# Wide attentions of an eight-layer kernel: values in the transposes' PSUM bank, and the small work of a unit placed in other steps

## What was changed

All of it is in `wide_attention`; the diff has no line in the gated attention.

1. In steps t = 0, 2 and 3 the values are written to bank 4, in step 1 to bank 0. Keys always go to bank 1 and queries to bank 0. The query's wait for the values' copy is left in step 1 only; in its place the turning of the next step's probabilities waits for that copy (in step 2 the wait stands where it stood, ahead of attend).
2. POOL spreads the high part of a context in step 3 and the low part in step 1 of the next unit, where both were in step 3. In attentions 0 and 1 its `rstd` moves from step 0 to step 3 of the unit before, ahead of that step's `scale_probs`. In attention 3 `finish`, `rstd` and the two halves of `add` get steps of their own.
3. VectorE takes the moments of a later group in step 2, behind `shift`, where it took them in step 0, ahead of `shift`. In attention 3 moments and `scale` move by a step or so.

```diff
     ps_t = c.ps[:, 4, :].rearrange("p (j q) -> p j q", q=P)
+    value_bank = lambda t: c.ps[:, 0 if t == 1 else 4, :]
     ps_o = c.ps[:, 5:7, 0:NJ * S].rearrange("p b (j q) -> p b j q", q=S)
     acc = c.ps[:, 7, :].rearrange("p (t c) -> p t c", c=D)
...
 
+    def has_third(it, u, last):
+        return not last and not (u == 1 and isinstance(it, int) and it == units // 2 - 2)
+
     def turns(u, t, last):
 
         return t == 1 and not last and (u == 0 or not null)
...
                     for t in range(TG):
                         un, n = Unit(it, u, passes), it * 8 + (4 * u + t)
                         end = last and u == 1
-                        if t == 2 and u == 0 and null and not last:
-                            split_rows(un.g + 1, 0)
+                        prior = not (isinstance(it, int) and it == 0)
+                        beyond = isinstance(it, int) and it >= c.ngroup - 2
+                        if null:
+                            if t == 2 and u == 0 and prior:
+                                finish(it - 1)
+                            if t == 2 and u == 0 and not last:
+                                split_rows(un.g + 1, 0)
+                            if u == 1 and t in (0, 2) and not beyond:
+                                norm.rstd(pool, it + 2, t // 2)
+                        elif t == 3 and has_third(it, u, last):
+                            norm.rstd(pool, un.k + 3)
                         if not (end and t == TG - 1):
                             scale_probs(n + 1, *one_on(un, t))
                         if t == 1 and not null and not last:
@@ -598,26 +613,24 @@
                         if t == 0 and not last:
                             pool.wait_ge(k_done, un.k * 4 + 4)
                             split(un.next().next())
+                        if t == 0 and not null and not prior and u == 0:
+                            norm.rstd(pool, 2)
+                        if t == 1 and not end and (prior or u):
+                            spread(un.next(), 1)
+                        if null and prior and u == 1:
+                            if t == 2:
+                                add(it - 1)
+                            if t == 3:
+                                add_rows(it - 1)
                         if t == 3 and not last:
                             pool.wait_ge(v_full, n + 1)
-                            spread(un.next().next(), 0), spread(un.next().next(), 1)
-                        if null:
-                            prior = not (isinstance(it, int) and it == 0)
-                            if prior and u == 0 and t == 1:
-                                finish(it - 1)
-                            if prior and u == 0 and t == 2:
-                                add(it - 1)
-                            if u == 1 and t < 2 and not (isinstance(it, int) and it >= c.ngroup - 2):
-                                norm.rstd(pool, it + 2, t)
-                        elif not last:
-                            if t == 0:
-                                norm.rstd(pool, un.k + 2)
-                            if t == 2:
-                                norm.bias(pool, un.k + 2)
+                            spread(un.next().next(), 0)
+                        if t == 2 and not null and not last:
+                            norm.bias(pool, un.k + 2)
 
             by_twos_and_last(pool, units // 2, body)
             if null:
-                finish(c.ngroup - 1), add(c.ngroup - 1)
+                finish(c.ngroup - 1), add(c.ngroup - 1), add_rows(c.ngroup - 1)
 
         @block.tensor
         def _(te):
...
@@ -751,6 +764,8 @@
                 end = last and u == 1
                 te.wait_ge(p_ready, n + 1)
                 need(te, pt_out, n)
+                if t != 2:
+                    te.wait_ge(v_done, n + 1)
                 if turns(u, t - 1, last):
                     te.wait_ge(ht_out, un.g + 2 if null else un.k + 3)
                 if null and t == 0 and u == 0:
@@ -765,7 +780,8 @@
                 elif not (isinstance(it, int) and it == 0):
                     project(n - 1, Unit(it - 1, 1, passes), TG - 1)
                 te.wait_ge(pt_out, n + 1)
-                te.wait_ge(v_done, n + 1)
+                if t == 2:
+                    te.wait_ge(v_done, n + 1)
                 if null and t == TG - 1 and un.p == 1:
                     te.wait_ge(r0_ready, un.g * 2 * TG + 2 * TG)
                     for tt in range(TG):
@@ -782,20 +798,25 @@
                 if turns(u, t, last):
                     turn(un.g + 1 if null else un.k + 2)
                 if not (end and t == TG - 1):
-                    if had_target(it, u, t, last):
-                        te.wait_ge(k_done, n + 6)
-                    value_job(*one_on(un, t), t % 2)
+                    if t == 1 and had_target(it, u, t, last):
+                        te.wait_ge(q_done, n + 6)
+                    if null and t == TG - 1 and un.p == 1:
+                        te.wait_ge(r0t_ready, un.g + 1)
+                    value_job(*one_on(un, t), value_bank(t))
                 if has_target(u, t, last):
                     target, j = target_of(un, t)
                     if had_target(it, u, t, last):
+                        te.wait_ge(k_done, n + 6)
+                    if t == 2:
+                        te.wait_ge(low, target.k + 1)
+                    key_job(target, j, 1)
+                    if t == 1:
+                        te.wait_ge(v_done, n + 2)
+                    elif had_target(it, u, t, last):
                         te.wait_ge(q_done, n + 6)
                     if t == 2:
-                        te.wait_ge(low, target.k + 1)
-                    key_job(target, j, 1 - t % 2)
-                    te.wait_ge(v_done, n + 2)
-                    if t == 2:
                         te.wait_ge(hq_low, target.g + 1)
-                    query_job(target, j, t % 2)
+                    query_job(target, j, 0)
                 if null_turns(u, t, last):
                     null_scores(un.g + 1, n + 3)
...
                             take_query(*((target_of(un, t - 1) if t else
                                           (Unit(it, 0, passes).next().next(), 1) if u else (Unit(it - 1, 1, passes).next().next(), 1))),
-                                       1 - t % 2)
+                                       0)
                         if null and t == TG - 1 and u == 1:
                             act.wait_ge(r_ready, un.g + 1)
                             A.activation(r0T[0:2 * HP, :], c.ps[0:2 * HP, 4, :], ACT.Copy).then_inc(r0t_ready, 1)
@@ -886,11 +907,11 @@
                         if turns(u, t, last):
                             take_hT(un.g + 1 if null else un.k + 2)
                         if not (end and t == TG - 1):
-                            take_values(n + 1, t + 1, t % 2)
+                            take_values(n + 1, t + 1, value_bank(t))
                         if turns(u, t, last) and not null:
                             rows_high(un.k + 2, u)
                         if has_target(u, t, last):
-                            take_key(*target_of(un, t), 1 - t % 2)
+                            take_key(*target_of(un, t), 1)
                         if null and t == 0 and u == 0 and not (isinstance(it, int) and it == 0):
                             act.wait_ge(acc_ready, un.g)
                             need(act, added, un.g - 1)
...
                                 add(it * 2)
                             elif not (isinstance(it, int) and it == 0):
                                 add(it * 2 - 1)
-                        if not null and not last and t == 0:
-                            norm.take_moments(ve, un.k + 2)
                         if t < 2 or not end:
                             if t == 2 and masked:
                                 mask_rows(un.next())
                             shift(n + 2, *two_on(un, t))
+                        if not null and isinstance(it, int) and it == 0 and u == 0 and t == 0:
+                            norm.take_moments(ve, 2)
+                        if not null and t == 2 and has_third(it, u, last):
+                            norm.take_moments(ve, un.k + 3)
                         if null:
                             prior = not (isinstance(it, int) and it == 0)
                             if prior and u == 0 and t == 1:
                                 finish_moments(it - 1)
                             if prior and u == 0 and t == 2:
                                 finish_scale(it - 1)
+                            if not beyond and u == 0 and t == 3:
+                                norm.take_moments(ve, it + 2)
                             if not beyond and u == 1 and t == 0:
                                 ve.wait_ge(ht_full, it + 2)
-                                norm.take_moments(ve, it + 2)
+                                norm.scale(ve, it + 2)
```

(20 more changed lines are left out.)

## The program it belongs to

```python
x = x + tanh(g_xattn[0]) * L0_xattn(_layernorm(x), ctx_768, mask0, W_q, W_k, W_v, W_o, b_o)   # 8 heads of 64
x = x + tanh(g_xattn[1]) * L1_xattn(_layernorm(x), ctx_768, Wq, Wk, Wv, Wo, bo)               # 8 heads of 64, no mask
x = x + tanh(g_xattn[3]) * L3_xattn(_layernorm(x), ctx_768, mask1, g_norm, null_kv, Wq, Wkv, Wout, g_out)  # 16 heads of 64

def attention(x, context):                  # context: 64 rows of 96 for each sequence
    q, k, v = heads(x @ Wq), heads(context @ Wk), heads(context @ Wv)
    attn = softmax(mask(q @ k.T * DIM_HEAD ** -0.5))
    return (attn @ v) @ Wo + bo
```

## The kernel as it stood

| what | value |
|---|---|
| median of 3 runs | 3243.49 us (3242.99 to 3244.15) |
| the profiled execution, its own time | 3244.79 us |
| its span in the trace | 3243.0 us |
| TensorE busy | 3020.5 us (93%) |
| VectorE busy | 2210.6 us (68%) |
| ScalarE busy | 1564.5 us (48%) |
| POOL busy | 1207.0 us (37%) |
| mean granted TensorE clock | 0.97 |

### Profiler output for the unedited kernel

The page is one execution under the profiler, slowest core; times in us unless marked ns, Lnnn a source line. Parts: engine busy times, 40 slices in busy tenths (PEclk is TensorE's granted clock), DMA queues, the critical chain, the costliest instruction groups (busy, mean ns, idle before and its releaser), DMA issues. The chain is left out here.

```text
span 3243.0 us, 90979 instructions
## 1 busy us (share of the span) xinstructions
PE 3020.5 (93%) x35250; PEld 2299.3 (71%) x35250; DVE 2210.6 (68%) x6052; ACT 1564.5 (48%) x2878; POOL 1207.0 (37%) x1408
## 2 busy tenths in 40 slices
PE   6999799999997999869997999999988999999978
PEld 5888645555455888746676888888877888888864
DVE  5777656666663555667787777777767777777765
ACT  4777411111113777546663333333326666666646
POOL 5666200000003677554440000000005676676653
PEclk9999899999998999989998999999999999999999
DMA  4100165666651000011101333333320000000001
GB/s 131 40 10 7 46 173 161 184 184 178 170 160 33 12 10 10 1 51 26 26 21 54 106 106 106 106 102 102 102 72 9 11 7 10 10 10 7 10 1 53
DMA packets 110919, 212.22 MB, mean 65 GB/s; under 512 B 18752, under 2 KB 30592, under 8 KB 110240
## 3 DMA queue, kind: packets, MB, share of 16 engines
q1 hardware_dynamic: 110240, 209.19, 22.1%
q10 hardware_dynamic: 512, 0.92, 0.1%
HBM read 198.50 MB, written 5.77 MB: 63 GB/s over the span
## 5 line engine op out<-in xcount | busy, mean ns | idle before, releaser
L342 PE MATMUL ps<-parts 128*128 128x512 f32 (+2 forms) x1568 | 641.9, 409 | 45.3 <-DVE parts L975 26.5
L343 PE MATMUL ps<-parts 128*128 128x512 f32 (+2 forms) x1568 | 565.6, 361 | 0.0
L344 PE MATMUL ps<-parts 128*128 128x512 f32 (+2 forms) x1568 | 564.4, 360 | 0.0
L312 POOL TENSOR_TENSOR rstd<-mv,eps 128x4 f32<-128x4 f32 x112 | 23.7, 211 | 1225.5 <-DVE mv L295 1225.5
L342 PEld LDWEIGHTS ps<-parts 128*128 128x128 f32 (+1 forms) x1568 | 299.3, 191 | 182.9 <-ACT work L817 99.8
L1886 ACT ACTIVATE work<-ps 128x512 f32<-128x512 f32 x272 | 162.4, 597 | 454.4 <-PE ps L344 454.2
L551 POOL TENSOR_TENSOR work<-work 128x512 f32<-128x512 f32 x256 | 267.0, 1043 | 195.0 <-DVE work L945 192.9
L344 PEld LDWEIGHTS ps<-parts 128*128 128x128 f32 (+1 forms) x1568 | 298.8, 191 | 47.0
L343 PEld LDWEIGHTS ps<-parts 128*128 128x128 f32 (+1 forms) x1568 | 301.2, 192 | 13.8
L1852 PEld LDWEIGHTS ps<-early,work 128*128 128x128 f32 x2176 | 281.7, 192 | 30.1 <-DVE work L1943 11.4
L1852 PE MATMUL ps<-early,work 128*128 128x128 f32 x2176 | 289.5, 276 | 8.1 <-DVE x L2050 8.1
(11 more groups left out here) (298 smaller groups left out, 6210.5 us busy)
## 6 DMA issues: line engine op xcount, KB each, us to landing
work<-gate_rows SPq DMA_DIRECT2D x128, 512.0 KB, 5.2
work<-expert_rows SPq DMA_DIRECT2D x512, 128.0 KB, 2.9
work<-gate_rows SPq DMA_DIRECT2D x128, 256.0 KB, 7.6
work<-in_ctxT SPq DMA_DIRECT2D x72, 192.0 KB, 2.4
out<-x SPq DMA_DIRECT2D x16, 256.0 KB, 2.3
work<-work SPq DMA_DIRECT2D x224, 16.0 KB
work<-work SPq DMA_DIRECT2D x16, 128.0 KB, 3.3
early<-in_l0f_w SPq DMA_DIRECT2D x1, 1536.0 KB, 7.8
```

The costliest lines, as they stand in the source:

```text
L342: T.matmul(out, lh, rh, start=True, stop=False)
L343: T.matmul(out, lh, rl, start=False, stop=False)
L344: return T.matmul(out, ll, rh, start=False, stop=True)
```

## Timing with the edit

Change in run time: -0.27%.

The changed kernel took 3237.26 us (median of 9 runs, 3232.81 to 3239.38), the kernel before 3245.54 us in the runs beside it (median of 9). The ratio is 0.9973, with a 95% interval of 0.9963 to 0.9983. By the medians that is 8.3 us faster, where 31 us were forecast, and outside the range of 3198 to 3234 us. The profiled execution took 3239.38 us, its span is 3237.4 us.

A forecast was written before the change was run, and what follows sets the result against it. TensorE's small gaps, and the softmax loop where it is as long as the step, were taken to set the end. Gains of 8 + 15 + 8 = 31 us from 3243.5 gave 3212; predicted 3213 us, range 3198 to 3234.

The forecast's parts named there:

- the sum: Whole kernel: gains of 8 us in attention 1, 15 in attention 0 and 8 in attention 3, together 31 us.
- POOL's spreading in its new step: Attention 3: spreading the work should end 10.1 us of waits for POOL, of which 4 us count as gain.
- The wait of the query for the values' copy: Wide attentions: the query's first matmul waits 0.15 us a step for the values' copy; goes in three steps of four.
- Attention 1 was to gain 8 us: Attention 1: 16 units x 3 x 0.15 = 7 us, and about 1 us from rows normalised sooner.
- Attention 0 was to gain 15 us: Attention 0: 7 us from the query's wait and 8 us from moving the moments to step 2.
- The delay of step 0: Attention 0: moments ahead of the mask make the exponential 0.87 us late, attend waits 0.48 us; 16 x 0.48 = 8 us.
- the softmax loop: Attention 3: attend, scores, softmax, copy, attend is as long as the step, so 4 of 14 us come through.
- The wait for the values' copy that the change puts ahead of the turning: Wide attentions: this wait comes over 0.6 us after the copy's end and should cost nothing.
- the strongest way to a slower kernel: POOL's normalising ahead of scaling probabilities: turning 0.6 us late in 64 units, 38 us lost against 20 gained, 3262 us.

The follow-up runs named there:

- the bank alone: The kernel before with only the values' bank and the TensorE and ScalarE waits belonging to it changed; 3238.5 us, ratio 0.9968.
- the new places alone: The kernel before with moments, rstd, scale, finish and add in their new steps, bank, waits and spreading as before; 3251.4 us, ratio 1.0009.
- the spreading alone: The kernel before with only POOL's spreading of the low part moved from step 3 to step 1; 3272.5 us, ratio 1.0071.

## Looking back

### Why the prediction was wrong

Terms: in each step TensorE turns the probabilities ("turning"), ScalarE copies them, TensorE multiplies them with the values ("attend"), makes scores, values, a key and a query block; a unit is four steps.

The forecast was 3213 us, 31 us gained; the measured gain is 8.3 us by the medians, so the direction was right and the size more than three times too large. The main cause is one operation that the sum did not hold: it counted POOL's spreading in its new step as a gain of some microseconds in attention 3, and put what it costs VectorE at nothing. The change moves POOL's spreading of a context's low part into step 1, where it closes a pause of POOL. In that pause VectorE made the mask rows of attention 0, in 0.29 us. Now POOL runs without a pause there, VectorE's `tensor_scalar` takes 2.65 us on the average, step 2's softmax is late, and TensorE stands 1.5 us in each unit. With nothing but that operation moved in the changed kernel, to behind the mask of the scores and two units ahead, it took 3216.7 us, 31 us under the kernel before by the medians and 26 us by the two spans: most or all of the forecast. With nothing but the spreading moved in the kernel before, that kernel took 0.71% longer, and attention 0 alone 17.4 us longer. With the spreading put back to its old step in the changed kernel, attention 0 became 17.3 us shorter; but attention 3 became 14 us longer, so the kernel took 3235.0 us, hardly less than the 3237.3 of the changed one.

The Trainium skill, in "SBUF — State Buffer", section "Who interferes with whom", says that a `tensor_scalar` of VectorE can run in a mode that takes the port pair shared with GpSimd, and that the one which starts first holds the pair for its whole instruction while the other is blocked. The traces agree that the operation is blocked: it takes 0.29 us where it starts in a pause of POOL, 2.55 us here. How long goes further than one instruction: it stayed blocked past the ends of two POOL instructions, and in one unit past three. Shown is that the operation waits for POOL; that the shared ports are the reason is what the page adds, and no run separated them from another cause.

Point by point:

- The wait of the query for the values' copy, 0.15 us in each step, was to go in three steps of four. Right: 53 of these waits in attention 0, from 60 to 340 us, became 13.
- Attention 1 was to gain 8 us, 7 from this wait and 1 from rows that are normalised sooner. Right in size, 8.3 us, but partly by luck, and the reason was only half told. With the bank alone it gained 0.0 us, with the new places alone 0.5 us, with both 8.3 us, whether the spreading stood in its old step or its new one. Each limit lay just behind the other: without the gap TensorE ran into rows that were not yet scaled, and with rows scaled sooner it still stood in the gap. A unit in the middle of the attention takes 20.50 us before, 20.39 with the bank alone, 20.41 with the places alone and 19.63 with both. Adding up single terms, as the sum did, does not show this. The luck: 0.87 us for a unit is more than the 0.5 us of the sum, and the first addition, which comes 1.2 us later behind the gated attention, and the last two units, which take 33.0 us instead of 31.2, give the surplus back.
- Attention 0 was to gain 15 us, 7 from the query's wait and 8 from the moments' new place. This is the step that failed: it lost 6.9 us. The delay of step 0 went, as forecast, but step 2 got a larger one from the mask's operation. From attend to attend that step takes 5.10 us before, 6.31 us in the changed kernel and 4.83 us with the mask's operation moved. Without the collision attention 0 gains 13.0 us. From addition to addition a unit then takes 19.66 us instead of 20.97, which is 1.3 us, more than the 0.93 us of the sum; the first units and the last two give some back.
- In attention 3 the softmax loop was to be as long as the step, so that of 14 us only 4 come through, and another 4 were to come from waits for POOL. The measured gain is 4.0 us with the last layer in it, not 8; from the first attend of the attention to its last it is 6.0 us (688.2 to 682.2 us), and the other 2 us were lost behind that. The loop was read rightly for a part of the steps: attend waits 0.15 to 0.17 us for the copy in three of eight steps (38 times from 2460 to 3100 us; the kernel before has none), and two of these three are now 4.95 us long. The turning waits for POOL no more (28 times and 9.9 us before, in 2460 to 3100 us). A part is taken back by VectorE's scaling of rows, which too meets POOL now, 0.58 and 0.46 us on the average instead of 0.34: behind it the subtraction is late, the null key's scores wait for it, and that step of each eight takes 6.11 us instead of 5.85. This was again a cost for VectorE that the sum had at nothing. Single terms do not add up here either: to the kernel before, the spreading alone added 10.7 us in this stretch and the new places alone 8.5, while all of the change took 4.0 away.
- The wait for the values' copy that the change puts ahead of the turning was to cost nothing. Right as long as a key and a query job follow the values. In the last two units none do, and there the turning waited 0.78 us twice: the last two units of attention 0 take 36.3 us with the bank alone, 36.0 us in the changed kernel, 34.3 us before. With the bank alone a lower granted clock has a part in it, 0.83 from 360 to 370 us against 1.00 before, so it stood at 1.2 GHz, the lower of its two levels, for a part of that stretch: behind waits of 1.28 and 0.78 us the turning at 365.4 us took 1.09 us instead of 0.60. How the 2 us divide between the two was not measured.
- As the strongest way to a slower kernel the forecast named POOL's normalising work ahead of the scaling of probabilities, with the turning late by it. The place, POOL, was right and the path was not: the turning did not wait for that scaling in attention 0. What came was POOL holding up VectorE.

The last of the softmax loop in attention 3 of the changed kernel, as the timeline shows it (VectorE's subtraction, the exponential, the copy, attend):

```profile
2685.59 0.68 DVE L958 TENSOR_TENSOR work<-ps,work 128x512 f32<-128x512 f32 x1
...
2686.31 0.64 ACT L855 ACTIVATE work<-work 128x520 f32<-128x520 f32 x1 [0.28 <-DVE work L958]
...
2686.85 0.58 ACT L897 ACTIVATE work<-ps 128x512 f32<-128x512 f32 x1
...
2687.57 0.69 PE L692 MATMUL ps<-work 64*64 64x64 f32 x32 [0.17 <-ACT work L897]
```

The four row scalings and the null key's scores a step later in the same group, where the kernel before has 1.10 us for the four and no such wait:

```profile
2691.14 2.08 DVE L304 TENSOR_SCALAR work<-x,mv,rstd 128x128 f32 x4
...
2696.59 0.65 PE L649 MATMUL ps<-l_wnull,work 128*64 128x16 f32 x16 [0.35 <-DVE work L958]
```

And the wait ahead of the turning in the last units of attention 0 with the bank alone:

```profile
356.53 0.63 PE L762 MATMUL ps<-ident,work 128*128 128x128 f32 x4 [0.78 <-ACT work L826]
...
360.27 0.60 PE L762 MATMUL ps<-ident,work 128*128 128x128 f32 x4
...
365.42 1.09 PE L762 MATMUL ps<-ident,work 128*128 128x128 f32 x4 [0.78 <-ACT work L826]
```

### What to carry to other kernels

When work moves on POOL, look at what VectorE does in the pause that it fills: an operation of 0.3 us can wait for longer than the POOL instruction under way, here past the ends of two or three, and it is the next instruction on VectorE's list, not that operation, that carries the delay to the path. Where two limits lie within a few tenths of a microsecond of each other, price them together and test them in pairs: here each alone was worth 0.0 and 0.5 us, and both 8.3 us. A wait that is hidden behind other work is only hidden where that work exists, so look at the last units too.

### What the runs showed of the hardware that was not expected

A `tensor_scalar` of VectorE from SBUF to SBUF (128 x 256) took 0.24 to 0.29 us where it started in a pause of POOL and 2.55 us when it came 0.6 us after the start of the second of five POOL instructions that followed each other without a pause. It did not get in at the first or the second end of a POOL instruction, 0.7 and 1.4 us after its own start, but only at the third, and once, at 3.75 us, only at the fourth. Why it was passed over at these ends was not tested. It is not so for every operation: of the row scalings (128 x 128) of the changed kernel that took over 0.42 us, 81 of 82 ended 0.08 to 0.09 us behind the first end of a POOL instruction that came after their start. In attention 1 one of the four in a unit waited so and took 1.3 to 1.4 us, and the others kept their 0.34 us, which makes a mean of 0.59 us.

Nor did every POOL instruction block the mask's operation. In attention 3 it took the same 0.29 us while POOL was in a `pow` of 128 x 4 that had started 0.38 us before it, here in the kernel before:

```profile
2508.55 1.01 POOL L557 TENSOR_TENSOR work<-work,half 128x4 f32<-128x4 f32 x1
...
2508.94 0.29 DVE L916 TENSOR_SCALAR work<-mask 128x256 f32 x1
```

VectorE's reductions, and its operations with an operand in PSUM, kept their durations beside the same large POOL instructions, 0.65 to 0.70 us in attention 0 of the changed kernel.
